# Softmax attention: score rows of two heads packed into the two halves of the partitions

**Profiler page.** How to read it: one execution, slowest core, us unless ns; L and a number is a source line. 1 busy time by engine, 2 the same in 40 slices (tenths; PEclk the granted TensorE clock), 3 DMA queues, 4 the chain that set the end, 5 groups by cost and what they waited for, 6 DMA issues and landing times. The chain is left out here.

```text
span 667.1 us, 7136 instructions
## 1 busy us (share of the span) xinstructions
PE 493.0 (74%) x2211; PEld 235.7 (35%) x2211; DVE 514.5 (77%) x543; ACT 310.7 (47%) x381; POOL 280.2 (42%) x174
## 2 busy tenths in 40 slices
PE   4998999887266666555665555568967899999975
PEld 1584585332022222222222222223332354545531
DVE  2563564647999999999999999996577677888713
ACT  3538638865533333333323333320541455566646
POOL 1222023402677777777757777777760000000000
PEclk9998998999588888899788888888985898999988
DMA  3300000000000000000000000000054111222001
GB/s 99 123 0 2 0 1 2 0 0 0 1 0 0 0 0 0 0 0 0 0 0 0 0 0 0 0 1 0 16 134 140 48 36 46 53 53 62 13 1 63
DMA packets 12218, 14.89 MB, mean 22 GB/s; under 512 B 2481, under 2 KB 9505, under 8 KB 12066
## 3 DMA queue, kind: packets, MB, share of 16 engines
q1 hardware_dynamic: 8442, 11.64, 6.1%
q10 hardware_dynamic: 3752, 2.93, 1.5%
HBM read 9.94 MB, written 4.19 MB: 21 GB/s over the span
## 5 line engine op out<-in xcount | busy, mean ns | idle before, releaser
L1025 POOL TENSOR_TENSOR hc<-hst,cs 128x1024 f32<-128x1024 f32 x64 | 208.2, 3272 | 77.5 <-DVE hst L991 56.6
L991 DVE TENSOR_TENSOR_SCAN hst<-dA,bu 128x1024 f32<-128x1024 f32 x64 | 206.8, 3270 | 0.0
L894 PE MATMUL Py<-hc,ident 128*128 128x512 f32 x256 | 138.2, 690 | 4.5 <-POOL hc L1025 4.5
L886 PE MATMUL Pbb<-bc,sel 128*128 128x512 bf16 x64 | 23.6, 458 | 110.1 <-DVE bu L985 102.5
L1450 DVE TENSOR_REDUCE mx<-S 128x2 f32<-128x512 f32 x128 | 84.2, 685 | 25.1 <-PE S L1312 23.3
L954 ACT ACTIVATE dA<-dt,acoef 128x1024 f32<-128x1024 f32 x64 | 73.1, 1147 | 63.9 <-DVE hst L991 60.3
L1431 ACT ACTIVATE E<-S 128x1024 f32<-128x1024 f32 x64 | 65.2, 1023 | 64.5 <-PE S L1380 64.4
L894 PEld LDWEIGHTS Py<-hc,ident 128*128 128x128 f32 x256 | 58.6, 230 | 74.0 <-issue 59.9
L959 ACT ACTIVATE cs<-Pcb 128x1024 f32<-128x1024 f32 x32 | 32.7, 1023 | 108.6 <-POOL hc L1025 87.5
L985 DVE TENSOR_TENSOR bu<-dtu,Pbb 128x1024 f32<-128x1024 f32 x64 | 74.3, 1199 | 1.4 <-PE Pbb L886 1.4
L1312 PE MATMUL S<-kst,qst 67*128 67x256 bf16 x256 | 56.0, 307 | 9.0 <-DMA kst<-k_parts 7.1
(11 more groups left out here) (248 smaller groups left out, 692.6 us busy)
## 6 DMA issues: line engine op xcount, KB each, us to landing
w<-a_w SPq DMA_DIRECT2D x1, 1396.0 KB, 6.0
qst<-q_parts SPq DMA_DIRECT2D x14, 96.0 KB
kst<-k_parts SPq DMA_DIRECT2D x14, 96.0 KB
xT<-a_x SPq DMA_DIRECT2D x2, 512.0 KB, 7.6
out<-xT SPq DMA_DIRECT2D x4, 256.0 KB, 2.0
qst<-q_parts SPq DMA_DIRECT2D x14, 64.0 KB
kst<-k_parts SPq DMA_DIRECT2D x14, 64.0 KB
q_parts<-qpart SPq DMA_DIRECT2D x3, 256.0 KB, 2.3
```

Source lines behind the costliest of these rows:

```text
L886: last = pe.matmul(out_[:, k:k + BANK], sel[:, bass.ds(n + which * NS, 1), :], bc[:, h * NH + k:h * NH + k + BANK], start=True, stop=True)
L894: last = pe.matmul(Py[c][:, k:k + BANK], ident[:, :], hc[parity][c][:, k:k + BANK], start=opens, stop=True, skip_group_check=True)
L991: dve.tensor_tensor_scan(hst[parity][c][:, :], dA[parity][c][:, :], bu[parity][c][:, :], 0.0, ALU.mult, ALU.add).then_inc(s_h, 1)
L1025: pool.tensor_tensor(hc[parity][c][:, :], hst[parity][c][:, :], cs[parity][:, :], ALU.mult).then_inc(s_hc, 1)
```

**Timings so far.**

| what | before |
|---|---|
| time, median of 3 runs | 667.49 us (665.05 to 672.42) |
| span of the profiled execution, which was not one of these | 667.1 us |
| TensorE, matmuls, busy | 493.0 us (74%) |
| VectorE busy | 514.5 us (77%) |
| ScalarE busy | 310.7 us (47%) |
| GpSimd busy | 280.2 us (42%) |
| size of one copy, from the list of DMA issues | write of a part 256 KB; load of queries or keys 32, 64 or 96 KB; mask 12 KB; maxima 4 KB |
| bytes moved by DMA | 14.89 MB, mean 22 GB/s |

**Reference program.**

```python
xn = layer_norm(x, norm_w, norm_b)
q = (xn @ q_w + q_b).reshape(Bx, Tx, H, -1)
k = (xn @ k_w + k_b).reshape(Bx, Tx, H, -1)
att = jnp.einsum('bnhl,bmhl->bnmh', q, k)
att = att + (1.0 - mask) * -1000000.0
att = jax.nn.softmax(att, axis=2)
v = ((xn @ v_w + v_b) * src_mask[:, :, None]).reshape(Bx, Tx, H, -1)
y = jnp.einsum('bnmh,bmhl->bnhl', att, v).reshape(Bx, Tx, D)
...
h = jax.nn.silu(layer_norm(y, sb_norm_w, sb_norm_b) * (1.0 + scale) + shift) @ out_w + out_b
return x + h
```

**Modification.** Heads j and j + 8 share a slot: one lies in partitions 0 to 53, the other in partitions 64 to 117. The mask follows directly behind the 48 product rows, and the maxima behind the mask. `qst` and `kst` have 8 slots in place of 16. TensorE takes two heads of a slot by turns, one product of the second scores from one partition half, one of the first scores from the other. Every load of half a batch becomes 14 copies, two sets of seven with half the length, and the maxima of half a batch move in 6 copies in place of 3. GpSimd's fills shrink. Cut to its core:

```diff
+        MASK_AT = 6 * W3
+        MAX_AT = MASK_AT + 3
+        KMAX, KEXP = MAX_AT, MAX_AT + 3
+        GROUPS, GROUP = 2, 64
+        SLOTS = H3 // GROUPS
...
-        LOADS = 16 * 7
+        LOADS = 16 * 7 * GROUPS
+
+        def head_at(k):
+
+            return k // GROUPS, k % GROUPS
...
                 def load(eng, b, p, i, written=None):
 
-                    heads = slice(i * HALF, (i + 1) * HALF)
+                    slots = slice(i * SLOTS // 2, (i + 1) * SLOTS // 2)
                     one = bass.ds(b, 1)
-                    eng.dma_start(kst[p][MASK_AT:KMAX, heads, :], mrow[:, bass.ds(b * T + 2 * N, T)].unsqueeze(1).to_broadcast(
-                        [3, HALF, T])).then_inc(s_ld[p][i], 16)
+
+                    def heads(g):
+                        return slice(g * SLOTS + slots.start, g * SLOTS + slots.stop)
+
+                    for g in range(GROUPS):
+                        eng.dma_start(kst[p][g * GROUP + MASK_AT:g * GROUP + KMAX, slots, :],
+                                      mrow[:, bass.ds(b * T + 2 * N, T)].unsqueeze(1).to_broadcast(
+                                          [3, SLOTS // 2, T])).then_inc(s_ld[p][i], 16)
...
-                    for j, times in ((0, 3), (1, 2), (2, 1)):
-                        src = q_parts[one, j, :, heads, :].rearrange("o c h t -> o c (h t)")
-                        eng.dma_start(qst[p][at:at + times * W3, heads, :],
-                                     src.to_broadcast([times, W3, HALF * T])).then_inc(s_ld[p][i], 16)
-                        at += times * W3
+                    for g in range(GROUPS):
+                        at = g * GROUP
+                        for j, times in ((0, 3), (1, 2), (2, 1)):
+                            src = q_parts[one, j, :, heads(g), :].rearrange("o c h t -> o c (h t)")
+                            eng.dma_start(qst[p][at:at + times * W3, slots, :],
+                                          src.to_broadcast([times, W3, SLOTS // 2 * T])).then_inc(s_ld[p][i], 16)
+                            at += times * W3
...
                         for j in range(3):
-                            sp.dma_start(qst[p][MAX_AT + j:MAX_AT + j + 1, i * HALF:(i + 1) * HALF, :],
-                                         nmT[i][j * HALF:(j + 1) * HALF, :]).then_inc(s_neg, 16)
+                            for g in range(GROUPS):
+                                at = j * HALF + g * HALF // 2
+                                sp.dma_start(qst[p][g * GROUP + MAX_AT + j:g * GROUP + MAX_AT + j + 1,
+                                                    i * SLOTS // 2:(i + 1) * SLOTS // 2, :],
+                                             nmT[i][at:at + HALF // 2, :]).then_inc(s_neg, 16)
...
                             for i in range(2):
-                                h = 2 * j + i
+
+                                k, other = 2 * j + i, 2 * j + 1 - i
+                                if not last_of_all:
+                                    pe.wait_ge(s_mx, (b + 1) * H3 + (2 * j + i - 1))
                                 for mt in range(2):
-                                    last = pe.matmul(S2[j % 2][:, i, mt, :], kst[p][0:KEXP, h, mt * 128:(mt + 1) * 128],
-                                                     qst[p][0:KEXP, h, :], start=True, stop=True)
+                                    last = pe.matmul(S2[j % 2][:, i, mt, :], rows_of(kst[p], k, KEXP, slice(mt * 128, (mt + 1) * 128)),
+                                                     rows_of(qst[p], k, KEXP, slice(0, T)), start=True, stop=True)
+                                    if i == 1 and mt == 1:
+                                        last.then_inc(s_s2, 1)
+                                    if not last_of_all:
+                                        scores_for_max(b + 1, other, 1 - p, mt)
                                 if i == 1:
-                                    last.then_inc(s_s2, 1)
                                     previous_set(b, j, p, first, 0)
-                                if not last_of_all:
-                                    if h % HALF == 0:
-
-                                        pe.wait_ge(s_ld[1 - p][h // HALF], (b + (2 + p)) * (LOADS // 2))
-                                    scores_for_max(b + 1, h, 1 - p, True)
                             previous_set(b, j, p, first, 1)
```

More of the change, by code:

```diff
@@ L1048, in cond_seq_kernel @@
         QPARTS, KPARTS = (0, 0, 0, 1, 1, 2), (0, 1, 2, 0, 1, 0)
-        MASK_AT, MAX_AT = 64, 96
-        KMAX, KEXP = MASK_AT + 3, MAX_AT + 3
+        MASK_AT = 6 * W3
[3 more added lines that the diff above has]
+        SLOTS = H3 // GROUPS
+        TWO_ONES = 1.0 + 0x3F80 / 2 ** 23
         VW = 32
         HALF = H3 // 2
-        LOADS = 16 * 7
+        LOADS = 16 * 7 * GROUPS
+        def head_at(k):
+            return k // GROUPS, k % GROUPS
         def softmax_layer():
@@ L1065, in softmax_layer @@
                 vs = [sb(f"vs{p}", [128, 2, H3, VW], f32, keep3) for p in range(2)]
-                qst = [sb(f"qst{p}", [128, H3, T], bf16, keep3) for p in range(2)]
-                kst = [sb(f"kst{p}", [128, H3, T], bf16, keep3) for p in range(2)]
+                qst = [sb(f"qst{p}", [128, SLOTS, T], bf16, keep3) for p in range(2)]
+                kst = [sb(f"kst{p}", [128, SLOTS, T], bf16, keep3) for p in range(2)]
                 identb = sb("identb", [128, 128], bf16, keep3)
@@ L1086, in load @@
+                    for g in range(GROUPS):
+                        eng.dma_start(kst[p][g * GROUP + MASK_AT:g * GROUP + KMAX, slots, :],
+                                      mrow[:, bass.ds(b * T + 2 * N, T)].unsqueeze(1).to_broadcast(
+                                          [3, SLOTS // 2, T])).then_inc(s_ld[p][i], 16)
                     if written:
                         eng.wait_ge(written["q"], 16 * 3)
-                    at = 0
-                    for j, times in ((0, 3), (1, 2), (2, 1)):
-                        src = q_parts[one, j, :, heads, :].rearrange("o c h t -> o c (h t)")
-                        eng.dma_start(qst[p][at:at + times * W3, heads, :],
-                                     src.to_broadcast([times, W3, HALF * T])).then_inc(s_ld[p][i], 16)
-                        at += times * W3
+                    for g in range(GROUPS):
[5 more added lines that the diff above has]
+                            at += times * W3
@@ L1094, in load @@
                     if written:
                         eng.wait_ge(written["k"], 16 * 3)
[L1096 to L1100, removed]
+                    for g in range(GROUPS):
+                        at = g * GROUP
+                        for times in (3, 2, 1):
+                            src = k_parts[one, 0:times, :, heads(g), :].rearrange("o j c h t -> (o j c) (h t)")
+                            eng.dma_start(kst[p][at:at + times * W3, slots, :], src).then_inc(s_ld[p][i], 16)
+                            at += times * W3
@@ L1108, in softmax_projections @@
                 names = ("mean", "z", "q", "q1", "q2", "q3", "r1", "k", "k1", "k2", "k3", "kr1",
-                         "v", "vk", "zero", "kst_zero", "ones", "identb")
+                         "v", "vk", "zero", "vs_ones", "ones", "identb")
                 s = {n: sem(f"a_{n}", on) for n in names}
@@ L1132, in _ @@
                             write(sp, 0, n, j)
-                    sp.wait_ge(s["ones"], 2)
+                    sp.wait_ge(s["ones"], 2 * GROUPS)
                     load(sp, 0, 0, 0, s_written[0])
@@ L1137, in _, with ones_around @@
                 def _(pool):
+                    def ones_around(tile):
+                        for g in range(GROUPS):
+                            pool.memset(tile[g * GROUP + 32:(g + 1) * GROUP, :, :].bitcast(f32), TWO_ONES).then_inc(s["ones"], 1)
                     pool.tensor_copy(identb[:, :], ident[:, :]).then_inc(s["identb"], 1)
-                    at = 0
+                    pool.wait_ge(s["identb"], 1)
+                    for tile in (qst[0], kst[0], qst[1], kst[1]):
+                        ones_around(tile)
+                    pool.wait_ge(s["ones"], 4 * GROUPS)
                     for p in range(2):
[L1141 to L1155, removed]
+                        pool.memset(vs[p][:, :, :, :], 0.0).then_inc(s["zero"], 1)
+                        pool.wait_ge(s["zero"], p + 1)
+                        pool.memset(vs[p][:, :, :, W3:W3 + 1], 1.0).then_inc(s["vs_ones"], 1)
+                    pool.wait_ge(s["vs_ones"], 2)
                 @block.tensor
@@ L1208, in _ @@
                 def _(dve):
-                    dve.memset(kst[1][:, :, :].bitcast(f32), 0.0).then_inc(s["kst_zero"], 1)
                     for q in four:
@@ L1235, in softmax_attention @@
             SETS = H3 // 4
+            NEG = 16 * 3 * GROUPS
             with ExitStack() as on:
@@ L1289, in _ @@
                             sp.wait_ge(s_ld[p][i], LOADS * B // 2)
-                    sp.wait_ge(s_neg, 3 * 16 * 2 * B)
```

(62 more changed lines are left out.)

**Predicted.** SyncE's queue was taken as the bound: 12.8 us for twenty copies against a 7.7 us half-batch. Loop 61 us and start 8 us more, 3 us given back, made 733 us, lowered to 728 us for cheaper short copies; range 703 to 744.

**Outcome.** The edit cost 9.6% of the run time.

The kernel after takes 732.48 us (median of 4 runs, 731.59 to 733.97) against 667.57 us before (4 runs): 1.0964 times as long, 95% interval 1.0918 to 1.1010. The forecast was 728 us, between 703 and 744. The traced execution has a span of 731.2 us, 64.1 us more than the one before.

What follows compares the result with a forecast made beforehand.

Steps and rivals of the forecast that it cites:

- The price of a copy goes by the copy and hardly by its size: SyncE's queue: halving each copy's length saves little, so twenty copies need 12.3 us per half-batch, 12.8 us with gaps.
- The maxima's copies stand behind the loads, so a full queue lies on the path: SyncE's queue in the loop: TensorE can't start its second scores without the maxima's copies, which wait behind the loads.
- The loop's 12 half-batches each grow by 5.1 us, 61 us: Attention loop: SyncE's issuing, 12.8 us with gaps against a 7.7 us half-batch, lengthens 12 half-batches, 61 us in all.
- The start costs 8 us, since two loads stand before the writes in ScalarE's queue: Before the loop: ScalarE issues two loads ahead of writes SyncE's loop waits for, each 4.0 us dearer, 8 us.
- The last one and a half batches, free of loads, give back 3 us: End of the attention: the last one and a half batches issue no loads and give back 3 us.
- Shorter copies may be slightly cheaper to issue, so 728 us in place of 733 us: Issue price of the halved copies: perhaps slightly lower, so the forecast was set at 728 us, below the summed 733 us.
- the intended gain: Score products in the loop: partition halves running side by side cut VectorE's 23.3 us wait for scores, at most 20 us.

**Why the prediction was right.**

**The cause.** The change doubled the copies that SyncE issues for half a batch from 10 to 20. Each costs nearly the same queue time at half the length (queries 0.71 us before, 0.73 us after; keys 0.36 and 0.38 us; mask 0.82 and 0.82 us; maxima 0.71 and 0.64 us), so the queue's work for half a batch went from 6.2 us, which fitted into a half-batch of 7.7 us (mean of 11, from mask copy to mask copy), to 12.1 us, which with its gaps became the half-batch: 12.9 us in the same mean. TensorE's wait for the row maxima, the last copies in that queue, went from 9.2 to 70.1 us. Cutting the copies in two in the old kernel, with nothing else changed, gave 733.4 us, the same as the whole change (732.5 us). Giving 8 of the 14 load copies of each half-batch to GpSimd in the new kernel gave 666.0 us, where the kernel before took 670.0 us on that chip.

**The price of a copy goes by the copy and hardly by its size.** Right for halving a copy, and it carried the forecast. It was read off before the change from a 256 KB write that held the queue for 0.37 us while a 4 KB copy of maxima held it for 0.71 us.

**The maxima's copies stand behind the loads, so a full queue lies on the path.** Right: TensorE's wait for them is where the time went (9.2 to 70.1 us), and SyncE itself no longer waited for TensorE in the loop (15.4 us before).

**The loop's 12 half-batches each grow by 5.1 us, 61 us.** Right: the loop grew from 89.4 to 151.0 us, by 61.6 us.

**The start costs 8 us, since two loads stand before the writes in ScalarE's queue.** About half of it: the loop began 4.3 us later. The two loads on ScalarE's queue did take 8.0 us more (8.6 us before, 16.7 us after), but the six writes behind them took less. ScalarE's queue in the old kernel and in the new one:

```profile
502.74 4.67 ACTq L1076 DMA_DIRECT2D q_parts<-qpart  x3
507.44 3.83 ACTq L1076 DMA_DIRECT2D k_parts<-kpart  x3
```

```profile
511.90 1.58 ACTq L1086 DMA_DIRECT2D q_parts<-qpart  x3
513.51 2.59 ACTq L1086 DMA_DIRECT2D k_parts<-kpart  x3
```

The writes held the queue for 8.5 us before and 4.2 us after. The old loads came so fast that the DMA engines were busy 0.64 of the time from 500 to 506 us (0.38 after), and the writes stood behind them in the queue. I read this as the engines' backlog being worked off while the dearer issuing went on; no run tested it alone. What fell short was this term: it added the issue time to a stretch that, by this reading, was partly bound by moving the data.

**The last one and a half batches, free of loads, give back 3 us.** They gave back 1.8 us.

**Shorter copies may be slightly cheaper to issue, so 728 us in place of 733 us.** By their time in the queue only the maxima's copies became cheaper. Half a batch's issuing took 12.1 us in place of the 12.3 us forecast, but the gaps took that back (0.65 us in place of 0.5 us in the half-batch shown). The sum without this correction, 733 us, came closer to the measured 732.5 us, and part of that is luck: the start was put 3.7 us too high, the giving back at the end 1.2 us too high and the loop 0.6 us too low, and these errors partly cancel. The loop's term, by far the largest, is no luck.

**Where the intended gain went.** It exists: products from the two partition halves start in pairs, 0.12 us per pair, where one product took 0.11 us. The Trainium skill, "TensorEngine Tiling (Array Packing)", section "Key Properties", says that different tiles can run matmuls in parallel. The trace agrees: the two products of a pair start within 0.01 us of each other. In the longer loop the saving only turned into waiting: the old kernel with the cut copies kept TensorE busy for 528.0 us and let it wait 39.5 us for the maxima, the changed kernel 490.6 us and 70.1 us, at the same end time. With the loop's copies for the second partition half left out, so that ten remained for half a batch and those heads were computed on old rows, the new order gave 660.6 us, 1.4% less than before, and VectorE, busy 18.90 of 20 us, was then the busiest engine. The forecast had put this gain at no more than 20 us; 9.4 us were seen (670.0 to 660.6 us on one chip), with a loop that began 3.7 us later than the old one. No run shows the gain in a kernel that does all the copies: with some of them given to GpSimd the time was that of the kernel before, within the noise (ratio 0.9963, 0.9926 to 1.0001).

**The lower clock** (0.66 to 0.81 in the loop) came with the copies and not with the new order. In the old kernel with its copies cut in two it was 0.50 to 0.84, and in the new kernel with ten copies left for half a batch it was 1.00 from 550 to 610 us. Nor did it set the pace: the changed kernel kept TensorE busy for 490.6 us and the old one with cut copies for 528.0 us, yet both had a half-batch of about 12.75 us.

**What to carry to other kernels.**

Count the copies of a loop pass and add up their issue times on each queue, beside the engines' busy time: the page calls no engine busy while it issues, so a queue that is 80% full, as SyncE's was before the change (6.2 of 7.7 us), looks idle. Here, cutting a transfer to fit a new layout cost by the number of pieces. Before packing rows for TensorE, see whether the copies that feed it can be kept as few or handed to a second queue that has room.

**What the runs showed of the hardware that was not expected.**

GpSimd's queue needed less time for the same copies than SyncE's: 3.33 us against 4.39 us for six query copies, 1.15 us against 1.63 us for two mask copies. For the queries this isn't because each copy is cheaper there. The query copies of the loads, in the changed kernel on SyncE and in the kernel that gave them to GpSimd (ns, least, median, most):

```profile
L1108 SPq DMA_DIRECT2D qst<-q_parts x84: 287/669/770, 488.6 to 672.6; - x84
L1110 POOL DMA_DIRECT2D qst<-q_parts x72: 537/577/598, 522.9 to 611.4; - x72
```

On SyncE, in the half-batch that begins at 641.19 us, the copies that repeat their source rows took 0.67 to 0.75 us and the two that don't 0.30 and 0.29 us, as little as a key copy (0.28 to 0.32 us), whether 48 or 16 KB were moved; GpSimd took 0.54 to 0.60 us for each. No run varied the repetition alone. The six copies by themselves come to 3.44 us, hardly more than GpSimd's 3.33 us. The other 0.95 us lay between them, where the trace has SyncE's register instructions for that line, which fill part of it. GpSimd's copies stood in an unrolled program with constant addresses and followed each other without gaps, SyncE's in a loop with addresses from registers. SyncE alone shows the same in the kernel that issues ten copies for half a batch: three query copies took 1.91 us in all where its first pass was unrolled and 2.12 us in the loop, though the copies by themselves took 1.82 and 1.76 us. GpSimd's copies landed 2.0 to 2.4 us (median of each kind) after their issue, which is short against the two batches that lie between a load and its use.
